# First weights issued ahead of x2 and x3, the stacks' constants written by two engines, and attention units split and placed anew

**Profiler page.** The page is one execution under the profiler, slowest core; times in us unless marked ns, Lnnn a source line. Parts: engine busy times, 40 slices in busy tenths (PEclk is TensorE's granted clock), DMA queues, the critical chain, the costliest instruction groups (busy, mean ns, idle before and its releaser), DMA issues.

```text
span 155.7 us, 3879 instructions; the slowest of 8 cores (153.5 to 155.7 us)
## 1 busy us (share of the span) xinstructions
PE 133.0 (85%) x1536; PEld 89.8 (58%) x1536; DVE 87.7 (56%) x171; ACT 86.5 (56%) x163; POOL 28.6 (18%) x72
## 2 busy tenths in 40 slices
PE   6996898969987896979798788979878989999770
PEld 2442665336745463646555576749667767999520
DVE  5756736967787976975867641553464236142131
ACT  4372443467577977866867579614517803235321
POOL 7814040153311101010400100012300003000031
PEclk9999999999999999999999999999999999999955
DMA  4838943069999950000000000000000000000001
GB/s 128 205 97 159 264 125 83 4 148 168 231 240 351 296 167 2 4 0 4 0 4 0 0 4 4 0 4 0 0 2 4 0 2 4 0 0 0 4 0 67
DMA packets 8354, 10.81 MB, mean 69 GB/s; under 512 B 1168, under 2 KB 7696, under 8 KB 8080
## 3 DMA queue, kind: packets, MB, share of 16 engines
q1 hardware_dynamic: 7520, 9.68, 23.8%
q0 software_dynamic: 256, 0.52, 1.5%
q10 hardware_dynamic: 560, 0.35, 1.0%
HBM read 8.71 MB, written 0.26 MB: 58 GB/s over the span
## 4 chain that ended last, share of the span: by engine, by line
PE 46%; DVE 15%; DMA 12%; issue 8%; ACT 8%; SPq 5%; POOL 4%; DVEq 0%; POOLq 0%; ACTq 0%
PE ps L500 24%; DVE mm L1153 7%; DMA x<-in_x 5%; DMA rows<-in_rows 4%; PE ps L777 4%; SPq L345 4%; PE ps L659 4%; PE ps L610 3%; ACT probs L943 3%; PE ps L639 3%; DMA kst<-khi 2%; PE ps L813 1%; PE ps L803 1%; PE ps L751 1%; ACT khi L884 1%
## 5 line engine op out<-in xcount | busy, mean ns | idle before, releaser
L943 ACT ACTIVATE probs<-ps,unfit 128x512 f32<-128x512 f32 x64 | 40.2, 686 | 9.0 <-PE ps L639 8.8
L1153 DVE TENSOR_REDUCE mm<-ps 128x2 f32<-128x1024 f32 x32 | 38.7, 1221 | 9.5 <-PE ps L610 8.6
L659 PE MATMUL ps<-probs,v 128*32 128x128 f32 x512 | 20.4, 278 | 1.8 <-ACT outT L949 1.8
L500 PE MATMUL ps<-tok,wff 128*128 128x128 f32 x128 | 15.6, 277 | 0.0
L659 PEld LDWEIGHTS ps<-probs,v 128*32 128x32 f32 x512 | 12.2, 109 | 5.6 <-ACT probs L943 2.8
L500 PEld LDWEIGHTS ps<-tok,wff 128*128 128x128 f32 x128 | 14.8, 192 | 0.4 <-issue 0.2
L610 PE MATMUL ps<-kst,qst 64*128 64x512 f16 x64 | 12.3, 386 | 2.5 <-DVE mm L1153 2.1
L813 PE MATMUL ps<-ones_b 128*128 128x512 bf16 x42 | 12.5, 436 | 1.2 <-POOL ones_b L404 1.2
L639 PE MATMUL ps<-qm,kst 64*128 64x128 f16 x256 | 12.6, 218 | 0.7 <-ACT probs L943 0.7
L992 ACT ACTIVATE kst<-ps,cols 128x128 f32<-128x128 f32 x16 | 5.0, 364 | 13.0 <-PE ps L500 13.0
L639 PEld LDWEIGHTS ps<-qm,kst 64*128 64x128 f16 x256 | 8.0, 94 | 5.2 <-ACT probs L943 2.3
(11 more groups left out here) (173 smaller groups left out, 220.8 us busy)
## 6 DMA issues: line engine op xcount, KB each, us to landing
wff<-in_Wff SPq DMA_DIRECT2D x1, 2048.0 KB, 14.0
x<-in_x SPq DMA_DIRECT2D x4, 256.0 KB, 5.9
wkv<-in_Wkv SPq DMA_DIRECT2D x4, 256.0 KB, 7.7
kst<-khi SPq DMA_DIRECT2D x16, 64.0 KB, 2.9
wff<-in_Wff SPq DMA_DIRECT2D x1, 1024.0 KB, 14.8
rows<-in_rows SPq DMA_DIRECT2D x1, 640.0 KB, 6.9
sel<-in_sel SPq DMA_DIRECT2D x1, 544.0 KB, 7.0
kst<-klo POOLq DMA_DIRECT2D x8, 64.0 KB, 2.9
```

The source lines that it names most:

```text
L500: mm_ = eng.matmul(out, lhs, rhs, start=(i == 0), stop=(i == len(terms) - 1))
L659: mm_ = eng.matmul(ps[VPAD * h:VPAD * h + VPAD, PV, P * (k % 2):P * (k % 2) + P], v1[:, key, HG * G + h, :], probs[:, half, h, P * kc:P * ...
L943: eng.activation(probs[:, half, 2 * q + t, :], ps[:, ST_BANKS[n % len(ST_BANKS)], :], ACT.Exp, scale=unfit[:, 0:1]).then_inc(exp_done, 1)
L1153: eng.tensor_reduce(mm[:, k % 2, blk, q, :], ps[:, bank(u):bank(u) + 2, :], AX.X, ALU.max).then_inc(slot_of(u), 1)
```

**Old kernel.**

| what | value |
|---|---|
| time, median of 2 runs | 158.8 us (158.03 to 159.57) |
| time of the profiled execution | 157.46 us |
| its span, slowest core | 155.7 us |
| TensorE busy, matmul | 133.0 us (85%) |
| VectorE busy | 87.7 us (56%) |
| ScalarE busy | 86.5 us (56%) |
| GpSimd busy | 28.6 us (18%) |
| spans of the 8 cores | 153.5 to 155.7 us |

**Reference program.**

```python
# x: (2, 1024, 256), ctx: (2, 77, 256), all float32
def attention(x, ctx, Wq, Wkv, Wo, bo):          # HEADS = 16, d // HEADS = 16 columns each
    q = x @ Wq
    k, v = jnp.split(ctx @ Wkv, 2, axis=-1)
    out = lowmem_attention(heads_to_batch(q), heads_to_batch(k), heads_to_batch(v))
    return batch_to_heads(out) @ Wo + bo         # softmax(q k^T * 64**-0.5) v per head

x = attention(ln32(x, ln1_s, ln1_b), ln32(x, ln1_s, ln1_b), Wq1, Wkv1, Wo1, bo1) + x
x = attention(ln32(x, ln2_s, ln2_b), context, Wq2, Wkv2, Wo2, bo2) + x
x = geglu_ff(ln32(x, ln3_s, ln3_b), Wff1, bff1, Wff2, bff2) + x

Q = x @ Wq.T + bq; K = ctx @ Wk.T + bk; V = ctx @ Wv.T + bv      # second layer
out = softmax(Q @ K.T / 16) @ V @ Wfc.T + bfc
return rms_norm(out + x, norm_w)
```

**Modification.** The first weights (`Wkv1`, first half, and `Wq1`) are issued before x2 and x3 and after x0 and x1, once GpSimd has filled its half of `kst` with the constant; VectorE fills the other half. `sel` is loaded in two parts. The other constants of GpSimd are written later. The copies to and from TensorE's banks are assigned anew to ScalarE and VectorE (`TA`, `PV2`, `TO2` are also split in two units each, and `PV` and `ST` are placed apart instead of together in `step`). `QM` and `QM2` spread over two banks and wait for the maximum only ahead of their last matmuls. The reciprocal of the scales (`UF`) is a unit of its own, and one scaling is folded into an added constant. The diff, cut to its core:

```diff
         PE_PLAN = """
-            T1.0.0@3 T1.0.1@1 tops.0@2 KP.0.0@3 T1.1.0@0 T1.1.1@1 QP@2 KP.0.1@3 QS.0@0 VP.0@1 S.0.0@2 S.0.2@1 VP.1@0 S.0.1@1 S.0.3@2 S.1.0@0 KP.1.0@3
-            KP.1.1@2 QM.0@0 S.1.1@1 QS.1@0
-            step.0.0 S.1.2@1
-            step.0.1 S.1.3@0 VP.2@1 S.2.0@0
...
-            step.2.0 S.3.3@0
-            step.2.1 S.4.0@1
-            step.2.2 S.4.1@1 QM.3@0
-            step.2.3 TO.1@0 S.4.2@1
-            step.3.0 S.4.3@0
-            step.3.1 S.5.0@1
-            step.3.2 QM.4@0 S.5.1@1 TO.2@0
-            step.3.3 S.5.2@1
...
-            attended TO.7@0 TA.1.0@2 T3.0@1 O.1.0@0 L1G@2 FF.0.0@0 T2.1@1 Q2P.1@2 N.0.0 Q2S.1.0@2 Q2S.1.1@1 S2.1.0@2 S2.1.1@0 FF.0.1@1 QM2.1.0@2
...
+            T1.0.0@3 T1.0.1@2 tops.0@1 KP.0.0@3 T1.1.0@0 T1.1.1@1 QP@2 KP.0.1@3 QS.0@0 VP.0@1 S.0.0@3 S.0.2@1 VP.1@0 S.1.0@1 S.0.1@2 S.0.3@0 KP.1.0@3
+            S.1.1@1 KP.1.1@2 QM.0@3 QS.1@0 S.1.2@1
+            ST.0.0 S.1.3@0
+            ST.0.1 VP.2@1 S.2.0@0 PV.0.0
+            ST.0.2 QM.1@1 tops.1@0
...
+            ST.1.2 PV.1.0 S.3.1@1 QM.2@0
+            ST.1.3 S.3.2@1
+            ST.2.0 S.3.3@0 PV.1.1 PV.1.2 S.4.0@1
+            ST.2.1 TO.0@0 PV.1.3
+            ST.2.2 S.4.1@1 PV.2.0
+            ST.2.3 QM.3@0 S.4.2@1 PV.2.1
+            ST.3.0 TO.1@0 PV.2.2
+            ST.3.1 S.4.3@0 PV.2.3 S.5.0@1
+            ST.3.2 PV.3.0
+            ST.3.3 QM.4@0 S.5.1@1 TO.2@0 PV.3.1
...
+            ST.6.2 Q2S.0.0@0 Q2S.0.1@1 S2.0.0@1 QM.7@0
+            ST.6.3 S2.0.1@0 PV.6.0 PV.6.1 TO.5@1 QM2.0.0@0
+            ST.7.0 QM2.0.1@1 ST2.0.0@0 PV.6.2 ST2.0.1@1 PV.6.3
+            ST.7.1 L1K.1@0 PV2.0.0@1 PV2.0.1@0 TO2.0.0@1
+            ST.7.2 TO.6@0 PV.7.0 TO2.0.1@1
+            ST.7.3 TA.0.1.0@0 PV.7.1 TA.0.1.1@0 L1K.0@1 O.0.1@0 PV.7.2 PV.7.3
+            attended TO.7@2 TA.1.0.0@1 TA.1.0.1@2 O.1.0@0 T3.0@1 L1G@2 FF.0.0@0 T2.1@1 Q2P.1@2 N.0.0 Q2S.1.0@1 Q2S.1.1@0 S2.1.0@2 S2.1.1@0 FF.0.1@1
+            QM2.1.0@2 QM2.1.1@0 ST2.1.0@1 ST2.1.1@2 FF.0.2@0 PV2.1.0@2 PV2.1.1@1 TO2.1.0@2 N.0.1 TA.1.1.0@1 TO2.1.1@2 N.0.2 TA.1.1.1@1 O.1.1@0
+            FF.0.3@2 L1V@0 T3.1@1 N.0.3 FF.1.0@1 FF.1.1@0 T4.0@2 FF.1.2@1 N.1.0 FF.1.3@0 LS.0@1 N.1.1 N.1.2 N.1.3 LT.0@1 T4.1@1 LV.0@2 LS.1@1 LT.1@0
+            LV.1@1"""
...
+            T1.0.0 normed tops.0 T1.1.1 KP.0.0 UF.0 QP KP.0.1 S.0.0 S.0.2 S.1.0 S.0.1 S.0.3 KP.1.0 S.1.1 KP.1.1 S.1.2 S.1.3 S.2.0 tops.1 S.2.1
+            S.2.2 S.2.3 S.3.0 UF.1 S.3.1 S.3.2 S.3.3 S.4.0 TO.0 S.4.1 QM.3 S.4.2 TO.1 S.4.3 S.5.0 S.5.1 TO.2 S.5.2 S.5.3 S.6.0 S.6.1 TO.3 S.6.2
+            TA.0.0.1 K2P O.0.0 S.6.3 S.7.0 ON.0.0 S.7.1 TO.4 T2.0 S.7.2 Q2P.0 S.7.3 OC.5 Q2S.0.1 S2.0.0 S2.0.1 TO.5 QM2.0.0 QM2.0.1 OC.6 L1K.1
...
+        def kst_pairs(o):
+
+            half = PAIRS // 2 * S // 2
+            return kst[:, :, :].rearrange("p s n -> p (s n)").bitcast(F32)[:, half * o:half * o + half]
...
             for i in range(KT // 2):
+                if i == 2:
+                    eng.wait_ge(kst_set[1], 1)
+                    eng.dma_start(wkv1[:, :, 0:D], chunks(a["Wkv1"])[:, :, 0:D]).then_inc(w_in["wk1"], 16)
+                    eng.dma_start(wq1[:, :, :], chunks(a["Wq1"])).then_inc(w_in["wq1"], 16)
                 eng.dma_start(x[:, 2 * i:2 * i + 2, :], x_v[:, 2 * i:2 * i + 2, :]).then_inc(w_in[f"x{i}"], 16)
-                if i == 1:
-                    eng.dma_start(wkv1[:, :, 0:D], chunks(a["Wkv1"])[:, :, 0:D]).then_inc(w_in["wk1"], 16)
-            eng.wait_ge(w_in["x2"], 16)
+            eng.wait_ge(w_in["x3"], 16)
+            eng.dma_start(sel[:, 0:K_SELECTORS, :], a["sel"][:, 0:K_SELECTORS, :]).then_inc(w_in["sel"], 16)
+            eng.dma_start(wkv1[:, :, D:2 * D], chunks(a["Wkv1"])[:, :, D:2 * D]).then_inc(w_in["wv1"], 16)
             eng.dma_start(ctxT[:, :, :], chunks(a["ctxT"])).then_inc(w_in["ctx"], 16)
             eng.dma_start(wq2[:, :, :], chunks(a["Wq2"])).then_inc(w_in["w2"], 16)
             eng.dma_start(wkv2[:, :, 0:D], chunks(a["Wkv2"])[:, :, 0:D]).then_inc(w_in["w2"], 16)
-            eng.dma_start(sel[:, :, :], a["sel"]).then_inc(w_in["sel"], 16)
...
                 for t, r in HIGH_PLACES:
                     stack_rows(eng, khi, o, i, t, r)
 
-            eng.wait_ge(kst_set, 1)
             for o in range(NC):
...
+            eng.wait_ge(kst_set[1], 1)
             alone(eng.memset(m_cols[:, :, :, :], 0.0))
...
-            alone(eng.memset(v1[:, :, :, DH:DH + 1], 1.0))
-            alone(eng.memset(v2[:, :, DH:VPAD], 0.0))
-            alone(eng.memset(v2[:, :, DH:DH + 1], 1.0))
-            alone(eng.memset(m2_cols[:, :, :, :], 0.0))
-            eng.sem_inc(m2_set, 1)
 
...
                 for t in range(2):
                     stack_rows(eng, klo, o, i, t, K_HALVES.index("l"), k_low)
 
+            eng.wait_ge(kst_set[0], 1)
             for i in range(2):
                 stack_low(0, i)
+            alone(eng.memset(v1[:, :, :, DH:VPAD], 0.0))
+            eng.memset(v1[:, :, :, DH:DH + 1], 1.0).then_inc(v_set, 1)
+            alone(eng.memset(v2[:, :, DH:VPAD], 0.0))
+            eng.memset(v2[:, :, DH:DH + 1], 1.0).then_inc(v_set, 1)
...
                 _, k = u
                 i, G = divmod(k, GROUPS)
-                eng.wait_ge(m_ready, k + 1)
                 for q in range(HP):
                     p = pair_of(G, q)
                     o, cut = p // HG, slice(P * i, P * i + P)
-                    mm_ = product(ps[:, bank(u), P * q:P * q + P],
-                                  halves(p, "q", qhi[:, o, cut], qlo[:, o, cut]) + [(m_cols[:, k % 2, q, :], identh)])
+                    for half, src in (("h", qhi), ("l", qlo)):
+                        eng.matmul(ps[:, bank(u, q), 0:P], selector(p, "q", half), src[:, o, cut], start=(half == "h"), stop=False)
+                eng.wait_ge(m_ready, k + 1)
+                for q in range(HP):
+                    mm_ = eng.matmul(ps[:, bank(u, q), 0:P], m_cols[:, k % 2, q, :], identh, start=False, stop=True)
                 return mm_
...
-            def step(k, i):
-                transposed(k, 2 * i)
-                kcs = (2 * (i % 2), 2 * (i % 2) + 1)
-                if i < 2:
-                    if k > 0:
-                        weigh(k - 1, 1, kcs)
-                else:
-                    weigh(k, 0, kcs)
...
-                eng.wait_ge((att_done, att2_done)[n], (GROUPS, 1)[n] * (i + 1))
-                for c in range(NC):
-                    mm_ = eng.transpose(ps[:, bank(u), P * c:P * c + P], att[:, n, i, P * c:P * c + P], ident)
-                return mm_
+                _, i, n, c = u
+                eng.wait_ge((att_done, att2_done)[n], (GROUPS, NC)[n] * i + (GROUPS // NC, 1)[n] * (c + 1))
+                return eng.transpose(ps[:, bank(u), 0:P], att[:, n, i, P * c:P * c + P], ident)
...
-                for j in range(HG):
-                    p = HG * o + j
-                    terms = halves(p, "q", q2hi[:, i, o, :], q2lo[:, i, o, :])
+                for pair in range(HG // 2):
+                    for j in (2 * pair, 2 * pair + 1):
+                        for half, src in (("h", q2hi), ("l", q2lo)):
+                            mm_ = eng.matmul(ps[:, bank(u, j % 2), P * pair:P * pair + P], selector(HG * o + j, "q", half), src[:, i, o, :],
+                                             start=(half == "h"), stop=(half == "l" and not with_max))
                     if with_max:
-                        terms.append((m2_cols[:, i, p, :], identh))
-                    mm_ = product(ps[:, bank(u), P * j:P * j + P], terms)
+                        eng.wait_ge(m2_ready, NC * i + o + 1)
+                        for j in (2 * pair, 2 * pair + 1):
+                            mm_ = eng.matmul(ps[:, bank(u, j % 2), P * pair:P * pair + P], m2_cols[:, i, HG * o + j, :], identh, start=False, stop=True)
                 return mm_
...
             def PV2(u):
-                _, i = u
-                for o in range(NC):
-                    emptied(eng, ("ST2", i, o))
+                _, i, o = u
+                emptied(eng, ("ST2", i, o))
                 emptied(eng, ("V2",))
-                for G in range(GROUPS):
+                eng.wait_ge(v_set, 2)
...
-                    mm_ = eng.transpose(ps[:, bank(u), P * G:P * G + P], out2T[:, i, G, :], ident)
+                _, i, o = u
+                emptied(eng, ("PV2", i, o))
+                for g in range(2):
...
+                if (i, n) == (0, 0):
+                    eng.wait_ge(w_in["wff2"], 16)
+                    eng.wait_ge(out_copied, STEPS)
...
+                    weigh(u[1], half, (2 * j, 2 * j + 1))
                 elif u == ("attended",):
-                    weigh(STEPS - 1, 1, range(HALF))
...
             eng.dma_start(cols[:, :], a["cols"]).then_inc(w_in["cols"], 16)
             eng.dma_start(consts[:, :], a["consts"]).then_inc(w_in["consts"], 16)
-            eng.dma_start(wq1[:, :, :], a["Wq1"].rearrange("(c p) n -> p c n", p=P)).then_inc(w_in["wq1"], 16)
...
-                if c == 0:
```

(204 more changed lines are left out.)

117 lines of the change are left out of this document (32 added, 85 removed).

**Estimate beforehand.** Bounds: x's arrival and the weight-scaling chain, then TensorE with VectorE's reduces behind it, then short dependent chains. Terms 0.8 + 1.2 + 1 + 1, about 4 us off 158.8, about 0.5 given back: 155.3 us, between 152.5 and 158.6.

**After the run.** Run time went down by 2.3%.

The changed kernel took 155.14 us (median of 11 runs, 153.32 to 158.68) against 158.96 us of the kernel before in the same sessions. The ratio is 0.977, with a 95% interval of 0.971 to 0.983. The forecast was 155.3 us. Each ratio in this document compares fast executions alone, each kernel with the one before in the same sessions, while a median takes in all executions, so the two need not agree to the last tenth.

What follows compares the result with a forecast made beforehand.

Steps and rivals of the forecast that it cites:

- The bound: Attention steps: TensorE, busy 17.24 of 20 us, is the limit; no placement wins more than about a seventh of some 70 us.
- The opening: Start: x2 and x3 statistics within 0.5 us of 10.47 us; four links of about 0.2 us leave the chain, 0.8 us less.
- The later wait for the maximum: Attention steps: product waits only before its last two of six matmuls; about 0.25 us on some five of eight steps, 1.2 us.
- The later place of the weighing: Attention steps: weighing the values later should remove perhaps 1 us of TensorE's waits.
- The halves of the second attention: After the steps: turning, weighing and output start as soon as their own half is there, put at 1 us.
- Two-bank evictions cost no more: Evictions: copying out two banks costs no more than copying out one.
- 0.5 us given back in new waits: Whole kernel: about 0.5 us of the roughly 4 us gain is lost to new waits.
- The sum: Whole kernel: 0.8 + 1.2 + 1 + 1, about 4 us less of 158.8 us, about 0.5 us given back: 155.3 us.
- The strongest way to the other side: Attention steps: later weighing keeps the probabilities' buffer from the exponentials, 0.5 us wait per step; x2, x3 1 us later; 161 us.

**Why the prediction was right.**

The main cause of the gain is that the attention units, from the first step to the second attention of the second query tile, are arranged so that TensorE stands still less. With all of that in place and the old opening the kernel took 155.92 us, 0.987 of the time before; with the new opening and the old arrangement it took 158.73 us, 1.002. The change as a whole gave 0.977 (158.96 to 155.14 us). On a core without disturbances the waits of TensorE fell in three places: for row maxima from 2.1 to 1.2 us, for the copy of the weighing's output from 1.7 to 0.7 us, for the split maximum from 1.2 to 0.3 us. Where the weighing of the values stands is what the rest depends on: put back alone, it made 161.22 us, slower than before the change. That figure is not the weighing's own gain, since the old order with the old weighing took 64.6 us for its steps and this mixture 68.1 us; it says that the two orders belong together. What the new assignment of the copies to ScalarE and VectorE brings by itself was not measured.

Point by point:

- *The bound.* The forecast had TensorE as the limit in the steps, with at most a seventh of some 70 us to win. TensorE went from 17.24 to 18.05 us busy in 20 us, and the steps of a core without disturbances from 64.6 to 62.9 us. This held.
- *The opening: x2 and x3 land within 0.5 us of before, and four links of 0.2 us leave the scaling chain, 0.8 us in all.* The first high half of the keys starts 0.9 us earlier on average over the cores (16.97 to 16.05 us), and the statistics of x2 and x3 at 9.7 to 10.9 us instead of 9.2 to 10.7 us. Size and mechanism held to this point. At the end of the kernel the term is not a constant: undoing the opening in the changed kernel cost 1.0%, and alone it was worth nothing (ratio 1.002). Alone it brought idle time of TensorE that the kernel before does not have, up to 1.75 us, on six of eight cores; the two cores without it had their last exponentials 1.2 to 1.3 us earlier than before.
- *The later wait for the maximum: 1.2 us.* With the wait ahead of all matmuls again the kernel took 156.73 us, 1.0% or about 1.5 us more. This held, as far as intervals that overlap a little can say.
- *The later place of the weighing: 1 us.* The direction held, the size has no single value. The weighing's waits for the copy of its output fell by 1.0 us, but the kernel with the old places alone is 4.3% slower than the changed one by the ratios (1.020 against 0.977). The forecast treated the placement as an independent term; it is a condition of the others.
- *The halves of the second attention: 1 us.* With each first half waiting for the second the kernel took 157.55 us, 1.8 us more by the ratios. The term was too small. The forecast looked for it only behind the steps; 0.9 us or more of it is in the steps (64.1 against 62.9 us on one core, 63.8 us on another), 1.4 us in the part from the first gate on (39.84 against 38.46 us), and only 0.2 us between the two.
- *Two-bank evictions cost no more.* The copy of `qm` took 0.38 us before and after, that of `q2m` 0.60 us on ScalarE and 0.69 us on VectorE before and after. This held.
- *0.5 us given back in new waits.* This term was too small, and its kind was not foreseen. Five of eight cores stand still for 1.4 to 1.7 us with no semaphore to wait for, while the feed-forward weights are being loaded (DMA share 0.96 on core 0), and three of these cores fall to half the clock afterwards. Core 0 needs 65.55 us for the steps that core 4 does in 62.89 us. The slowest core stands still for another 1.9 us near 26 us, for a stack of keys, with half the clock behind it, and has its first exponential 2.1 us or more after all others.
- *The sum.* A core without disturbances won 4.8 us, and 3.8 us were left in the median. That the total came out at the forecast is in part luck: the halves, which were worth more than their term, and the new waits, which cost more than theirs, lie on opposite sides.
- *The strongest way to the other side* was the weighing holding up the exponentials through their buffer, 0.5 us in each step. On a core without disturbances it happened once, for 0.9 us, while ScalarE's waits for the transposed scores between 33 and 98 us fell from 8.5 to 4.9 us. The reverse order, weighing too early, is the one that costs.

The idle time without a releaser is most likely an instruction fetch. The profile's queue of kind "instruction" moves 0.20 MB in 12 packets, 16 KB each. The Trainium skill, "Runtime: NRT & Kernel Launch", section "Instruction fetch mechanics", says that each sequencer fetches its next 16 KiB page over a DMA queue of its own while it runs the current one, and that the cost is mostly hidden. The packet size agrees with this case's trace; if the idle time is such a fetch, the hiding fails here for 1.4 to 1.7 us.

Three things in the traces speak for it. In the changed kernel every core that stops does so ahead of the same matmul, the 440th. Its next packet of that queue starts late, at 53.0 to 56.4 us, and TensorE goes on 2.3 to 3.1 us after that start; the two cores that don't stop have theirs at 49.65 and 51.48 us. And the stop goes with how far TensorE has come when the packet starts: at most 398 matmuls on these two cores and on all eight of the kernel before, 404 on the core that stops for 0.41 us, 418 or more on the five that stop for longer. So the kernel before has none of it, with the same loads, where the packet starts earlier in the program. When the weights were loaded in pieces this packet came earlier, at no more than 374 matmuls, and nothing stopped at that place; but two cores stopped at an earlier one, up to 49 us, while weights were loading too.

That the loads are what makes the packet late is argued from this one run. What the idle time costs in the measured time stays open: with the weights in pieces the kernel took 155.25 us in 4 executions, ratio 0.973 (0.956 to 0.990), which can't be told from the changed kernel.

**What to carry to other kernels.**

In a kernel whose engines run in a fixed order, put a consumer where its input is surely ready and let independent units stand ahead of it: the weighing placed too early made the kernel 4.3% slower, more than the whole change won. Terms of such a rearrangement don't add up; try each alone and undo each in the whole, since the opening was worth nothing in the one and 1% in the other. When a chain gets shorter, look at what the long weight loads coincide with, for idle time with no releaser.

**What the runs showed that was not expected.**

- TensorE stood still up to 2.47 us with no semaphore to wait for, in the changed kernel on six of eight cores, and in the attention steps of the kernel before on none. Large weight loads were mostly under way (DMA share 0.65 to 1), but they need not be: with the opening undone, core 3 stood still for 1.23 us up to 56.3 us while its DMA share from 55 to 56 us was 0.03. There, too, the instruction packet started 2.4 us before TensorE went on.
- A core that stood still so was in some cases granted half the clock within 2 us: core 0 shows 1.00 up to 56 us and 0.50 from 58 to 60 us, while TensorE had again been busy the whole time since 56 us. Core 6, with 1.64 us of idle, kept its clock.
- The stacks of the keys came late on single cores with the new opening: in the six profiles that have it, 12 of 48 cores wait 0.6 to 1.9 us for one; in the two with the old opening, 2 of 16 cores wait 0.3 and 0.5 us. In four of the six, the changed kernel among them, such a core is the slowest, and the slowest core sets the time. On core 5 of the changed kernel the last of these transfers landed 4.2 us after its issue, on core 4 after 3.0 us, though the DMA share on core 5 was 0.02 from 25 to 27 us. Why stays open.
